# Two mixture-of-experts stages of a Trainium2 kernel: the last batch goes densely through all eight experts, the other seven stay dispatched

## The chip, the core and the metric

The program runs on one core of a Trainium2 chip. The metric is device time in microseconds (us) of one execution. Engines are TensorE (PE; its weight loads are PEld), VectorE (DVE), ScalarE (ACT), GpSimd (POOL) and SyncE (SP, which here only issues DMAs). DRAM and SBUF are joined by DMA; indirect DMAs, with one row index per partition, are issued by POOL.

## The reference

Input x is 8 batches of 512 rows of 128 features. Four residual steps follow each other, each on a layer norm of x: a local and a global attention (16 heads), a mixture of experts (MoE), a Mamba-like state-space mixer (head dimension 128, state 128), and the same MoE again:

```python
x = x + attn_a(layernorm(x)); x = x + ffn(layernorm(x))
x = x + attn_b(layernorm(x)); x = x + ffn(layernorm(x))

def ffn(inputs):                       # N = 4096 rows, E = 8 experts
    C = N // E
    probs = softmax(x @ Wr + br); gate = max(probs); idx = argmax(probs)
    mask = one_hot(idx, E)
    pos = cumsum(mask, axis=0) * mask                    # rank of a row in its expert
    mask = mask * (pos < C)                              # capacity 512
    combine = (gate * mask_flat * one_hot(idx, E))[..., None] * one_hot(pos, C)
    expert_in = einsum('nd,nec->ecd', x, combine)        # gate * x
    h = relu(expert_in @ W1 + b1); eo = h @ W2 + b2
    return einsum('ecd,nec->nd', eo, combine)
```

A row's rank runs over all 4096 rows in order, so a batch's positions need the counts of the batches before it; the last batch's positions are the last to be known.

## The kernel before

A batch c is 512 rows, as T = 4 tiles of 128 rows (partition) by 128 features. The five engines run their own programs in order and meet at semaphores; no scheduler reorders anything. x lives in SBUF as `x1`.

**Global attention** runs in slots u = 0..31 (batch c = u // 4, group g = u % 4), each of four parts k = 0..3. `slot_tasks(u)` (L396) lists side tasks that share one PSUM bank M, one after the other (semaphores `m_full`, `m_free`): mt (row maxima), ot, tt, dd (output transposes, their transpose, output projection and residual), and the router of the first MoE for the batch before: xt (transposes of the normed x), lg (logits), ps (positions). DVE adds `router_shift`, `router_pick` (the expert), `router_gate`; ACT an exponential; POOL the layer norm `ffn_norm`, the running counts `ffn_prefix` and `ffn_rows` (slot numbers, gated rows, four indirect scatters L809 into the DRAM buffer `slot_a`). The router of batch 7 can begin only after its `dd`; a final slot u = 32 with six parts holds ot, tt, dd, xt, lg, ps of batch 7.

**Experts of MoE 1**, `experts(0)` on PE (L2059) and `experts_n(0)` on ACT. When all scatters have landed, SP loads each expert's 512 slots (L572). Expert e is a pipeline: four transposes on PE (L2068), a copy on ACT (L1145), the hidden product on PE (L2076), relu on ACT (L1149), four output products on PE (L2084), bias and gate on DVE (L1636, L1638); SP stores the result to `slot_y` (L576). PE's order is transposes e, hidden e-1, outputs e-2. After the last store POOL gathers rows back into `x1` with an accumulating indirect DMA (L883): four of batch 0 and three of batch 1, and only then `norm_rs(0)` (L898), with which the mixer starts. The transposes of the mixer's weights (`setup_mamba`, L2050) stand on PE ahead of the experts.

**Mixer**, steps s = 0..9: step s projects and convolves batch s, finishes batch s-1, and routes batch s-2 for the second MoE (logits, pick, positions, gate, `ffn2_rows`, `ffn2_scatter` L856 into `slot_b`, each row with its own number and residual). Step 9 holds only the routing of batch 7.

**Experts of MoE 2**, `experts(1)`: the same pipeline from `slot_b` (SP L584), with bias, gate and residual on DVE (last L1814); POOL scatters each expert's four tiles straight to the output (L951): 32 indirect DMAs.

Each expert has one of `EQ` = 4 output tiles `n_ye`, so expert e waits for the store or scatters of expert e-4.

## Time and profile before

| | us |
|---|---|
| median of 3 runs | 1081.08 (1078.74 to 1084.15) |
| the profiled execution's own time | 1080.64 |
| its span, first to last instruction | 1078.9 |
| its mean granted TensorE clock | 0.858 of 2.4 GHz |

Busy over the span: PE 72%, DVE 71%, ACT 52%, POOL 51%. These shares mix stages with different limits. The profile's 40 slices of 27 us show where they drop: slices 24 and 25 (648 to 701 us), the dispatch of batch 7 and the gathers, and the last three (998 us on). A row of the trace gives the start, the duration, engine, line, operation and count; a row of the view by stretches gives each engine's busy time, the granted clock as a share of 2.4 GHz (0.50 is 1.2 GHz), and the DMA's share and rate.

### The profile page before, as it was taken

The numbers are of one execution on the slowest core, as the hardware profiler recorded it, in microseconds if no ns is written. First come the engines' busy times: TensorE is split into PE (matmuls) and PEld (weight loads), VectorE is DVE, ScalarE is ACT, GpSimd is POOL, SyncE is SP. The second block draws the span as 40 slices with busy tenths as digits, with TensorE's granted clock in tenths as the row PEclk, the third lists the DMA queues.
The fourth block names the chain that finished last, engine by engine and source line by source line (L and its number), as shares of the span: only waits on it lengthen the run. The fifth ranks groups of instructions, "written<-read, shape, count | busy, mean of one in ns | idle before, by whom it ended". The sixth has DMA issues, their size and how long they took to land. (4 is left out here: it accounts for less than half of the span.)

```text
span 1078.9 us, 15024 instructions
## 1 busy us (share of the span) xinstructions
PE 781.4 (72%) x4755; PEld 426.8 (40%) x4757; DVE 770.2 (71%) x1629; ACT 558.6 (52%) x1200; POOL 547.8 (51%) x860
## 2 busy tenths in 40 slices
PE   3865558769998888898998964457877778775260
PEld 2464456212232322222222232325665566664140
DVE  4889995448998888888899621367888988773050
ACT  2501104227887878787888842225556565462130
POOL 5577777202253746455462632241667666443255
PEclk9976688678999999999999975768889998787585
DMA  7082000052222222222100003310111011000220
GB/s 182 1 165 71 4 0 0 12 129 31 32 37 36 42 39 37 40 34 34 32 3 2 3 0 79 88 18 2 21 37 29 13 22 21 11 11 11 89 78 10
DMA packets 60186, 40.64 MB, mean 38 GB/s; under 512 B 9967, under 2 KB 58439, under 8 KB 60113
## 3 DMA queue, kind: packets, MB, share of 16 engines
q1 hardware_dynamic: 43696, 29.12, 13.2%
q10 hardware_dynamic: 8224, 6.34, 2.7%
q0 software_dynamic: 8192, 4.29, 2.4%
q8 instruction: 35, 0.57, 0.2%
q14 instruction: 39, 0.31, 0.1%
HBM read 15.51 MB, written 18.97 MB: 32 GB/s over the span
## 5 line engine op out<-in xcount | busy, mean ns | idle before, releaser
L1443 DVE TENSOR_REDUCE arena<-ps 128x1 f32<-128x512 f32 x512 | 322.0, 684 | 58.5 <-PE ps L1961 55.5
L1116 ACT ACTIVATE arena<-ps 128x512 f32<-128x512 f32 x512 | 276.4, 595 | 58.8 <-PE ps L1972 55.2
L1961 PE MATMUL ps<-arena 48*128 48x512 bf16 x512 | 165.4, 395 | 8.4 <-DVE arena L1443 6.7
L1972 PE MATMUL ps<-arena 51*128 51x512 bf16 x512 | 155.5, 386 | 9.9 <-DMA arena<-arena 7.4
L1983 PE MATMUL ps<-arena 128*32 128x512 f32 x1024 | 137.2, 608 | 4.1 <-ACT arena L1087 3.2
L1972 PEld LDWEIGHTS ps<-arena 51*128 51x128 bf16 x512 | 31.6, 94 | 147.9 <-ACT arena L1116 118.2
L1675 DVE SCALAR_TENSOR_TENSOR arena<-ps,arena 128x511 f32<-128x511 f32 (+2 forms) x96 | 71.3, 745 | 7.5 <-ACT arena L1203 5.3
L883 POOL DMA_INDIRECT x<-slot_y,arena x32 | 51.4, 1605 | 47.8 <-DMA slot_y<-arena 32.1
L1882 PE MATMUL ps<-arena,ident 128*128 128x128 f32 x512 | 62.4, 288 | 10.6 <-ACT arena L972 10.6
L1882 PEld LDWEIGHTS ps<-arena,ident 128*128 128x128 f32 x512 | 62.7, 205 | 14.2 <-DVE arena L462 11.1
L774 POOL TENSOR_TENSOR arena<-arena 128x8 bf16<-128x8 bf16 x48 | 9.6, 200 | 106.0 <-DVE arena L1496 103.3
L457 POOL TENSOR_TENSOR arena<-arena 128x1024 f32 (+1 forms) x20 | 55.7, 2783 | 12.8 <-DVE arena L1367 6.5
L462 POOL TENSOR_TENSOR arena<-arena 128x1024 f32<-128x1024 f32 x16 | 48.3, 3050 | 21.4 <-ACT arena L1006 21.4
L1006 ACT ACTIVATE arena<-arena 128x1024 f32<-128x1024 f32 x4 | 4.2, 1056 | 93.5 <-DVE arena L1392 93.5
L718 POOL TENSOR_SCALAR arena<-arena 128x16 bf16<-128x16 f32 x32 | 8.6, 268 | 84.6 <-DVE arena L1443 49.2
L1961 PEld LDWEIGHTS ps<-arena 48*128 48x128 bf16 x512 | 35.3, 94 | 38.1 <-DVE arena L1443 28.3
L462 DVE TENSOR_TENSOR arena<-arena 128x1024 f32<-128x1024 f32 x16 | 41.7, 2666 | 4.9 <-ACT arena L1006 4.9
L951 POOL DMA_INDIRECT out<-arena x32 | 31.6, 987 | 25.2 <-DVE arena L1814 15.7
L1203 ACT ACTIVATE arena<-ps,arena 128x512 f32<-128x512 f32 x32 | 24.9, 779 | 33.6 <-PE ps L2134 33.4
L1367 DVE TENSOR_REDUCE arena<-arena 128x128 f32<-128x1024 f32 x32 | 37.6, 1216 | 2.9 <-POOL arena L457 2.5
L856 POOL DMA_INDIRECT slot_b<-arena x32 | 32.3, 1010 | 13.9 <-issue 7.3
L809 POOL DMA_INDIRECT slot_a<-arena x32 | 32.3, 1008 | 13.8 <-issue 7.3
(288 smaller groups left out, 1717.6 us busy)
## 6 DMA issues: line engine op xcount, KB each, us to landing
arena<-arena SPq DMA_DIRECT2D x168, 64.0 KB
slot_b<-zeros ACTq DMA_DIRECT2D x1, 4128.0 KB, 27.9
arena<-slot_b SPq DMA_DIRECT2D x8, 516.0 KB, 7.1
slot_a<-zeros ACTq DMA_DIRECT2D x1, 2064.0 KB, 14.8
arena<-slot_a SPq DMA_DIRECT2D x8, 258.0 KB, 5.6
arena<-in_attn_a_x SPq DMA_DIRECT2D x8, 256.0 KB, 4.2
slot_y<-arena SPq DMA_DIRECT2D x8, 256.0 KB, 2.3
out<-x SPq DMA_DIRECT2D x8, 256.0 KB, 2.4
```

The costliest lines, as they stand in the source:

```text
L457: return eng.tensor_tensor(dst, q, k, ALU.mult)
L462: return eng.tensor_tensor(dst.rearrange("p c (h d) -> p c h d", h=H), vals, pr, ALU.mult)
L809: nc.gpsimd.indirect_dma_start(out=slot_a, out_offset=bass.IndirectOffsetOnAxis(ap=n_i4[p][:, t:t + 1], axis=0), in_=n_xg[p][:, t], in_off ...
L883: nc.gpsimd.indirect_dma_start(out=x1[:, T + b * T + t, :], out_offset=None, in_=slot_y, in_offset=bass.IndirectOffsetOnAxis(ap=n_gi[:, b ...
L1116: nc.scalar.activation(eb[q % 8][:], ps[:, ST + q % 3, :], ACT.Exp, scale=SCALE).then_inc(K["exp"], 1)
L1367: return nc.vector.tensor_reduce(sc[:, c].rearrange("p h c -> p c h"), src.rearrange("p c (h d) -> p c h d", h=H), AX.X, ALU.add)
L1443: nc.vector.tensor_reduce(mx[u % 2][:, k, h:h + 1], ps[:, SS + s % 3, :], AX.X, ALU.max).then_inc(K["max"], 1)
L1675: last = nc.vector.scalar_tensor_tensor(m_acc[:, c, j:], ps[:, (1 + c) % 3, 0:S - j], cw[:, c, k:k + 1], m_acc[:, c, j:], ALU.mult, ALU.add)
L1882: last = nc.tensor.matmul(ps[:, 4 + c // 4, c % 4 * P:(c % 4 + 1) * P], ident[:], src[:, x], start=x == 0, stop=x == NC - 1)
L1961: nc.tensor.matmul(ps[:, SS + s % 3, :], qpk[c % R][lo:lo + PROD, hp, k * P:(k + 1) * P], kpk[c % R][lo:lo + PROD, hp, :], start=True, sto ...
L1972: nc.tensor.matmul(ps[:, ST + q % 3, :], kpk[c % R][lo:lo + KA, hp, k * P:(k + 1) * P], qpk[c % R][lo:lo + KA, hp, :], start=True, stop=Tr ...
L1983: last = nc.tensor.matmul(ps[32 * j:32 * j + 32, PV, :], va[c % R][:, kt, g * NJ + j, :], eb[(NJ * n + j) % 8][:], start=kt == 0, stop=kt ...
```

## The change

The last batch is no longer scattered to slots. Its rows, times their gate, are transposed once and sent through all eight experts; DVE adds each expert's output to `x1`, scaled per row by gate if that row picked the expert and is within capacity, else zero. `b2` comes in once by a small product. The other seven batches are dispatched as before, and their experts are started when batch 6 is scattered; the router of batch 7 is interleaved with them.

- `slot_tasks`: in the last batch's slots the router of batch 6 moves two to three parts ahead; slot 32 loses xt, lg, ps.
- MoE 1: all routed experts, then all dense ones. PE does xt of batch 7 after item 2, lg after 3, ps after 5, `dense_start` after 8.
- The mixer's weight transposes move into slot 32.
- MoE 2: step 9 is gone. Items are R0 to R4, D0, D1, R5, D2, D3, R6, D4, D5, R7, D6, D7 (R routed, D dense); batch 7 is normed, routed and prepared between R0 and D0. SP stores the last batch with one plain DMA.
- The mixer's buffers are laid out so that slots can be loaded while batch 7 is finished; SP also waits for the last readers of the lower ones.
- Fetches of batch 7 (four gathers) and its eight scatters are gone.

```diff
+LAST = B - 1
+WORK = ([(ROUTED, e) for e in range(E)] + [(DENSE, e) for e in range(E)],
+        [(ROUTED, e) for e in range(5)] + [(DENSE, 0), (DENSE, 1), (ROUTED, 5), (DENSE, 2), (DENSE, 3), (ROUTED, 6), (DENSE, 4), (DENSE, 5),
+                                           (ROUTED, 7), (DENSE, 6), (DENSE, 7)])
...
-                todo += [[(3, "tt", c - 1)], [(0, "dd", c - 1)], [(3, "xt", c - 1)], [(0, "lg", c - 1), (3, "ps", c - 1)]][g]
+                if c < LAST:
+                    todo += [[(3, "tt", c - 1)], [(0, "dd", c - 1)], [(3, "xt", c - 1)], [(0, "lg", c - 1), (3, "ps", c - 1)]][g]
+                else:
+                    todo += [[(3, "tt", c - 1)], [(0, "dd", c - 1)], [(1, "xt", c - 1), (3, "lg", c - 1)], [(0, "ps", c - 1)]][g]
...
+            sp.wait_ge(K["n_ye"], len(WORK[0]) + WORK[1].index((DENSE, E - 1)) + 1)
+            sp.dma_start(out[LAST].rearrange("(t p) d -> p t d", p=P), x1[:, T + LAST * T:T + B * T]).then_inc(K["o_fill"], 16)
...
+                if e == 0:
+                    ffn2_prefix(LAST)
...
+            def gated_rows(f):
...
+                for t in range(T):
+                    last = nc.scalar.activation((n_xg, o_xg)[f][1][:, t, 0:D], n_xn[:, t], ACT.Copy, scale=n_gate[:, t:t + 1])
+                last.then_inc(K["n_routed" if f == 0 else "o_routed"], 1)
...
+                    if f == 0:
+                        if i == 2:
+                            evac_xt(LAST)
+                        if i == 5:
+                            router_exp(LAST)
+                        if i == 6:
+                            gated_rows(0)
+                        if i == 7:
+                            dense_in(0)
+                    else:
+                        if i == 1:
+                            ffn2_norm(LAST)
+                        if i == 3:
+                            ffn2_evac(LAST)
+                        if i == 4:
+                            ffn2_exp(LAST)
+                            gated_rows(1)
+                            dense_in(1)
...
+            def dense_output(f, i, e):
+
+                k = len(WORK[0]) * f + i
+                dve.wait_ge(K["n_y"], k + 1)
+                for t in range(T):
+                    xl = x1[:, T + LAST * T + t, :]
+                    last = nc.vector.scalar_tensor_tensor(xl, ps[:, 4 + k % 2, t * P:(t + 1) * P], d_s[:, t, e:e + 1], xl, ALU.mult, ALU.add)
...
+                    routed_output(e)
+                    if e == 1:
+                        ffn2_shift(LAST)
+                        ffn2_pick(LAST)
+                    if e == 2:
+                        ffn2_gate(LAST)
+                        dve.wait_ge(K["o_gate"], B)
+                        gate_of_experts()
...
+                def dense_start():
+
+                    pe.wait_ge(K["n_routed" if f == 0 else "o_routed"], B)
+                    for t in range(T):
+                        last = nc.tensor.transpose(ps[:, 6, t * P:(t + 1) * P], (n_xg, o_xg)[f][1][:, t, 0:D], ident[:])
+                    last.then_inc(K["d_pe"], 1)
+                    pe.wait_ge(K["d_dve"], f + 1)
+                    for t in range(T):
+                        last = nc.tensor.transpose(ps[0:E, 7, t * P:(t + 1) * P], d_s[:, t], ident[:])
+                    last.then_inc(K["d_pe"], 1)
+                    pe.wait_ge(K["n_w"], 48)
+                    pe.wait_ge(K["d_act"], 2 * f + 2)
+                    for t in range(T):
+                        last = nc.tensor.matmul(ps[:, 6, t * P:(t + 1) * P], d_sT[:, t * P:(t + 1) * P], d_b2, start=True, stop=True)
+                    last.then_inc(K["d_pe"], 1)
```

In the rows below, a line number belongs to the kernel that the row is of. **PE, from the last output projection of the attention (dd of batch 7) to expert 0 of MoE 1**, before:

```order
L1928 MATMUL ps<-woT_g,arena 128x128 [waits m_free]
L1928 MATMUL ps<-woT_g,arena 128x128 x3
L1934 MATMUL ps<-ident,arena 128x128 [waits n_xn,m_free]
L1934 MATMUL ps<-ident,arena 128x128 x3
L1939 MATMUL ps<-wr,arena 128x8 [waits m_free]
L1939 MATMUL ps<-wr,arena 128x8 x3
L1944 MATMUL ps<-arena,uptob 128x32 [waits n_pre,m_free]
L1945 MATMUL ps<-arena,onesb 128x32
L2050 MATMUL ps<-ident,arena 128x128 [waits mamba_w,m_free]
L2068 MATMUL ps<-ident,arena 128x128 [waits n_in0,n_w,mamba_wTs]
```

and with the change:

```order
L2050 MATMUL ps<-woT_g,arena 128x128 [waits m_free]
L2050 MATMUL ps<-woT_g,arena 128x128 x3
L2176 MATMUL ps<-ident,arena 128x128 [waits mamba_wTs] x2
L2191 MATMUL ps<-ident,arena 128x128 [waits n_in0,n_w,mamba_wTs]
L2191 MATMUL ps<-ident,arena 128x128 x3
```

Nothing of batch 7's router stands ahead of expert 0 any more; the mixer's weight transposes (L2176) stand between the attention's last tasks.

**PE, around the output products of R7 in MoE 1** with the change (before, these products, L2084, are followed at once by the mixer's first transposes, L2122):

```order
L2203 MATMUL ps<-arena 128x512 [waits n_hT,n_xeTs]
L2212 MATMUL ps<-arena 128x128 [waits n_ye,n_hT]
L2219 MATMUL ps<-ident,arena 128x128 [waits n_routed]
L2223 MATMUL ps<-ident,arena 8x128 [waits d_dve]
L2228 MATMUL ps<-arena 128x128 [waits d_act,n_w]
L2203 MATMUL ps<-arena 128x512 [waits n_hT,d_act]
L2212 MATMUL ps<-arena 128x128 [waits n_ye,n_hT]
```

The first two rows are the hidden product of R7 and the outputs of R6; the three of `dense_start` and the hidden product of D0 follow, and the last row is the outputs of R7: `dense_start` moved in ahead of them.

**POOL, from batch 7's last work in the mixer to the first output scatters of MoE 2**, before:

```order
L821 TENSOR_SCALAR arena<-arena 128x4 [waits pool_chain]
L822 TENSOR_TENSOR arena<-arena 128x4 [waits pool_chain]
L774 TENSOR_TENSOR arena<-arena 128x8 [waits o_one]
L856 DMA slot_b<-arena 4096x258 [waits o_row,o_routed]
L856 DMA slot_b<-arena 4096x258 x3
L951 DMA out<-arena 4096x128 [waits n_ye,o_fill]
L951 DMA out<-arena 4096x128 x3
```

and with the change:

```order
L851 TENSOR_SCALAR arena<-arena 128x4 [waits pool_chain]
L852 TENSOR_TENSOR arena<-arena 128x4 [waits pool_chain]
L980 DMA out<-arena 4096x128 [waits n_ye,o_fill]
L980 DMA out<-arena 4096x128 x3
L804 TENSOR_TENSOR arena<-arena 128x8 [waits o_one]
L980 DMA out<-arena 4096x128 [waits n_ye,o_pre]
L980 DMA out<-arena 4096x128 x3
```

The scatters into `slot_b` of batch 7 are gone, and its counts (L804) moved in between the output scatters of R0 and of R1.

## Rows read from the trace of the kernel before

**Rows 1.** Stretches in us: length, busy us (instructions) per engine, clock, DMA share, GB/s.

```profile
core 0: us, PE busy (x) PEld busy (x) DVE busy (x) ACT busy (x) POOL busy (x), PEclk, DMA share, GB/s
...
640.00:664.50 24.50, 5.53 (x23) 4.25 (x24) 5.09 (x26) 2.98 (x12) 9.44 (x20) 0.50 0.08 20
669.00:689.20 20.20, 17.55 (x101) 12.46 (x99) 10.98 (x16) 8.56 (x15) 0.00 (x0) 0.98 0.36 100
...
993.00:1020.40 27.40, 3.23 (x14) 2.63 (x14) 4.34 (x24) 2.99 (x7) 9.01 (x21) 0.50 0.13 39
...
1030.30:1043.00 12.70, 11.71 (x68) 8.24 (x66) 9.44 (x22) 5.84 (x10) 9.23 (x9) 1.00 0.02 2
```

**Rows 2.** Timeline of POOL, 631 to 706: start, duration, line, operation [idle before].

```profile
631.96 0.23 POOL L784 TENSOR_SCALAR arena<-arena 128x4 f32<-128x4 f32 x1 [0.97 <-POOL arena L780]
...
639.83 0.98 POOL L809 DMA_INDIRECT slot_a<-arena  x1 [0.30 <-issue]
...
648.99 0.76 POOL L774 TENSOR_TENSOR arena<-arena 128x8 bf16<-128x8 bf16 x3 [6.74 <-DVE arena L1496]
...
659.34 0.97 POOL L809 DMA_INDIRECT slot_a<-arena  x1 [0.30 <-issue]
692.38 1.66 POOL L883 DMA_INDIRECT x<-slot_y,arena  x1 [32.07 <-DMA slot_y<-arena]
...
705.30 0.24 POOL L898 TENSOR_SCALAR arena<-arena 128x4 f32<-128x4 f32 x1
```

**Rows 3.** Timeline of PE (matmuls), 622 to 687.

```profile
622.04 1.06 PE L1939 MATMUL ps<-wr,arena 128*128 128x8 f32 x8
...
635.97 2.08 PE L1928 MATMUL ps<-woT_g,arena 128*128 128x128 f32 x8 [0.69 <-ACT arena L1072]
...
664.53 1.08 PE L2068 MATMUL ps<-ident,arena 128*128 128x128 f32 x4 [11.78 <-DMA arena<-slot_a]
...
674.17 0.60 PE L2068 MATMUL ps<-ident,arena 128*128 128x128 f32 x4
674.70 1.13 PE L2076 MATMUL ps<-arena 128*128 128x512 f32 x2
675.67 1.05 PE L2084 MATMUL ps<-arena 128*128 128x128 f32 x8
676.56 0.60 PE L2068 MATMUL ps<-ident,arena 128*128 128x128 f32 x4
...
685.23 2.10 PE L2084 MATMUL ps<-arena 128*128 128x128 f32 x16
```

**Rows 4.** Timeline of DVE (router of batch 7, then a residual of the mixer).

```profile
647.39 0.19 DVE L1477 TENSOR_TENSOR arena<-ps,br 128x32 f32<-128x32 f32 x1 [3.83 <-PE ps L1939]
...
648.72 0.19 DVE L1496 TENSOR_TENSOR arena<-arena 128x32 bf16<-128x32 f32 x1
...
993.01 1.12 DVE L1759 SCALAR_TENSOR_TENSOR x<-ps,arena,x 128x128 f32<-128x128 f32 x4 [7.09 <-PE ps L2229]
```

**Rows 5.** Timeline of ACT, step 8 of the mixer.

```profile
968.42 1.65 ACT L1173 ACTIVATE arena<-x,arena 128x128 f32<-128x128 f32 x4 [1.14 <-POOL arena L822]
```

**Rows 6.** Timeline of POOL, 987 to the end.

```profile
987.07 0.97 POOL L856 DMA_INDIRECT slot_b<-arena  x1 [0.31 <-issue]
...
1014.48 0.97 POOL L856 DMA_INDIRECT slot_b<-arena  x1 [0.30 <-issue]
1031.19 0.97 POOL L951 DMA_INDIRECT out<-arena  x1 [15.74 <-DVE arena L1814]
...
1071.24 0.97 POOL L951 DMA_INDIRECT out<-arena  x1 [0.30 <-issue]
```

**Rows 7.** Timeline of PE, 989 to 1047.

```profile
989.19 3.78 PE L2229 MATMUL ps<-arena 128*128 128x128 f32 x16 [2.13 <-ACT arena L1259]
...
1020.42 1.12 PE L2068 MATMUL ps<-ident,arena 128*128 128x128 f32 x4 [14.74 <-DMA arena<-slot_b]
...
1045.32 1.92 PE L2084 MATMUL ps<-arena 128*128 128x128 f32 x8 [2.94 <-DVE arena L1814]
```

More of the change, by code:

```diff
@@ L870, in _ @@
                     ffn_norm(c - 1)
-                if g == 3 and c >= 1:
+                if c >= 1 and g == (3 if c < LAST else 2):
                     ffn_prefix(c - 1)
@@ L925, in _ @@
             fetch(1, range(T - 1))
-            for s in range(B + 2):
+            for s in range(B + 1):
                 if once(s):
@@ L932, in _ @@
                     ffn2_prefix(s - 2)
-                if once(s + 1):
+                if s + 1 < LAST:
                     fetch(s + 1, (T - 1,))
@@ L941, in _ @@
                     out_bias(s)
-                if once(s + 2):
+                if s + 2 < LAST:
                     fetch(s + 2, range(T - 1))
@@ L1106, in slot @@
                 c, g = divmod(u, NG)
-                for k in range(T if u < NU else T + 2):
+                for k in range(T if u < NU else 3):
                     if 0 <= u < NU:
@@ L1280, in _ @@
             act.wait_ge(K["m_cw"], 2)
-            for s in range(B + 2):
+            for s in range(B + 1):
                 now, old = once(s), once(s - 1)
@@ L1313, in _ @@
                     conv_tanh(s, 3)
-                if old:
+                if once(s - 1) and s - 1 < LAST:
                     ffn2_norm(s - 1)
@@ L1317, in _ @@
                     decay_matrix(s)
-                if old:
+                if once(s - 1) and s - 1 < LAST:
                     ffn2_evac(s - 1)
@@ L1544, in _ @@
                 slot(u)
-            router_gate(B - 2)
             normalise(NU - 1)
@@ L1764, in _ @@
             norm_stats(0)
-            for s in range(B + 2):
+            for s in range(B + 1):
                 now, old = once(s), once(s - 1)
@@ L1803, in _, with routed_output @@
                     norm_stats(s + 1)
-            for e in range(E):
+            def routed_output(e):
                 q = e % EQ
@@ new lines, in experts @@
+                for i in range(len(WORK[f]) + 2):
+                    if i < len(WORK[f]) and WORK[f][i][0] == ROUTED:
+                        transposes_n(WORK[f][i][1])
+                    if 1 <= i <= len(WORK[f]):
+                        hidden_n(i - 1)
+                    if i >= 2:
+                        outputs_n(i - 2)
+                    if f == 0:
+                        if i == 2:
+                            pe.wait_ge(K["m_free"], M_AT["xt", LAST])
+                            ffn_transposes(LAST)
+                        if i == 3:
+                            pe.wait_ge(K["m_free"], M_AT["lg", LAST])
+                            ffn_logits(LAST)
+                        if i == 5:
+                            pe.wait_ge(K["m_free"], M_AT["ps", LAST])
+                            ffn_positions(LAST)
+                        if i == 8:
+                            dense_start()
+                    else:
+                        if i == 3:
+                            ffn2_transposes(LAST)
+                        if i == 4:
+                            ffn2_logits(LAST)
+                        if i == 5:
+                            ffn2_positions(LAST)
+                            dense_start()
@@ L2232, in _ @@
             pe.wait_ge(K["m_const"], 1)
-            for s in range(B + 2):
+            for s in range(B + 1):
                 now, old = once(s), once(s - 1)
@@ L2269, in _ @@
                     b_times_c(s)
-                if old:
+                if old and s - 1 < LAST:
                     ffn2_transposes(s - 1)
```

237 lines of the change are left out of this document (149 added, 88 removed).

## The prediction

> **What bounds the kernel now.** I read the share of each engine first, saw no engine above 72%, and so went to the 40 slices, then to the view by stretches where the slices are thin, and last to the timelines of POOL and PE there. The view by stretches shows three kinds of time. From 640 to 664.5 us no engine is busy for even half of it: PE 5.53 and DVE 5.09 of 24.5 us [rows 1]. That is the router of batch 7 and its scatters, a serial chain with nothing beside it. From 669 to 689.2 PE is the bound of the experts, 17.55 of 20.2 us at a granted clock of 0.98 [rows 1]. From 993 to 1020.4, the same serial chain for the second MoE, PE is busy 3.23 of 27.4 us at 0.50 [rows 1]. After it POOL's output scatters set the end: 32 of them, starts from 1031.19 to 1071.24, one per (1071.24 - 1031.19) / 31 = 1.29 us, though each is shown busy for 0.97 [rows 6]. The Trainium skill, Perfetto Trace Analysis, section GPSIMD Engine Instruction, says to time such instructions by start-to-start spacing and not by duration; the rows agree, for 32 times 0.97 = 31 us would not reach from 1031.19 to the last start.
>
> The change takes both serial chains off the path, and lays new work onto the pipelines behind them. I cost it as four moves.
>
> **1. MoE 1 starts earlier.** Two things must be ready for expert 0.
>
> The slots: batch 6 must be scattered. Now its logits start at 622.04 [rows 3], and POOL's first operation of `ffn_rows(6)` at 631.96 [rows 2], since pick, positions and gate are spread over slot 31. In the changed slots the logits move to the end of slot 30, about 620.5 by the spacing of the parts, and shift and pick follow at once, 648.72 + 0.19 - 647.39 = 1.52 us [rows 4]. POOL's counts take 0.76 [rows 2], positions and gate about 1.2 more with their waits. That gives POOL a start near 626, 6.0 us before 631.96. The last scatter then ends at 639.83 + 0.98 - 6.0 = 634.8 [rows 2]. From the end of the last scatter to expert 0 on PE it takes 664.53 - (659.34 + 0.97) = 4.2 us [rows 2, 3], so slots are there at 639.0.
>
> PE: the output projection ends at 635.97 + 2.08 = 638.05 [rows 3]. The transposes of normed rows that now sit behind the maxima in part 1 of slot 30 make PE wait for a copy on ACT and ACT for PE, which I put at 1 us (bounds 0 and 2). The nine weight transposes, at 1.08 / 4 = 0.27 us each cold [rows 3], partly fill waits for DVE and ACT; the last two and their copies stand after the projection, about 1 us. So PE is free at about 640.0, and this is later than the slots. MoE 1 starts at 640.0 (639 to 642) instead of 664.53: **-24.5 us**.
>
> The layer norm and the gate of batch 7 are hidden. DVE finishes the norm near 644.6, and PE asks for it after item 2, at least 7 us after the start. The mixer's constants on DVE are in the same gap.
>
> **2. What is queued in front of the last routed output of MoE 1.** PE is the bound there, so every insertion counts until R7's outputs: transposes of batch 7 0.6, logits 1.06 [rows 3] with a wait of 0.5 for the ACT copy before them, positions 0.2, a late copy of R7's rows on ACT, behind four gated rows of 1.65 [rows 5], of which I count 1.2, `dense_start` 3.0 (transposes 0.6, two copies on ACT at 8.56 / 15 = 0.57 each [rows 1] with hand-overs, the b2 product 1.0), and the hidden product of D0 at 675.67 - 674.70 = 0.97 [rows 3]. Sum **+7.5 us** (5.5 to 12). R7's outputs now end 685.23 + 2.10 - 664.53 = 22.8 us after the start [rows 3]; then 30.3. From that end to POOL's first gather are 692.38 - 687.33 = 5.05 us, and to `norm_rs(0)` another 705.30 - 692.38 = 12.92, seven gathers [rows 2]. So the mixer starts at 640.0 + 30.3 + 18.0 = 688.3.
>
> The eight dense experts run under the store and the gathers. A routed expert costs PE 676.56 - 674.17 = 2.39 us; without transposes it is 676.56 - 674.70 = 1.86 [rows 3]. DVE's four accumulating operations are like the mixer's residual, 1.12 for four [rows 4], below 1.86. Eight make 14.9 us on PE, 1.3 on DVE behind the last: the end is 640.0 + 30.3 + 14.9 + 1.3 = 686.5, and the statistics of batch 0, which DVE can only do after them, end about 1.25 later, 687.8. `norm_rs(0)` waits for them too, at 688.3. The cover is thin, 0.5 us: if the dense experts take longer, all of it is seen. Net of 1 and 2: **-17.0 us**.
>
> **3. The mixer.** Steps 0 to 8 keep their instructions. Four gathers of batch 7 leave POOL, which waits for DVE in the mixer rather than the other way round; I count nothing (0 to -2).
>
> **4. MoE 2 starts at batch 6's scatters.** They end at 987.07 + 0.97 = 988.04, batch 7's at 1014.48 + 0.97 = 1015.45 [rows 6]. From there to expert 0 are 1020.42 - 1015.45 = 4.97 us [rows 6, 7]. 988.04 + 4.97 = 993.0, and PE's output projection of batch 7 ends at 989.19 + 3.78 = 992.97 [rows 7]: two conditions at one time. So 993.0 instead of 1020.42: **-27.4 us**. Batch 7's own row norm needs the residual at 993.01 + 1.12 [rows 4], and is wanted on ACT only after R1.
>
> Behind it, POOL remains the bound if it is never starved. It takes R0's four scatters, then waits for the counts of batch 7: ACT's norm (1.65 [rows 5]) delays R2's copy and with it R1's outputs by 1.8 us; then come batch 7's transposes, R4's transposes, R3's hidden product, the logits, and on DVE 1.52 for shift and pick [rows 4]. I get `o_one` 8.1 us after R0's output, the counts 1 us later, and the fifth scatter at 9.85 instead of 6.0: **+3.85 us**. This is the price of `ffn2_prefix(LAST)` with R1 to R7's 28 scatters queued behind it. Later, PE waits in `dense_start` about 4 us for gate, gated rows and copies. POOL has R1 to R3 in stock, 15 us, in that time. Then two dense experts and a routed one take PE 2 x 1.86 + 2.39 = 6.1 us, and POOL asks for one routed expert per 4 x 1.29 = 5.2, so three groups eat 2.8 us of the stock. R7 comes 1.5 us early at full clock and about 1.3 late if each restart is at 1.2 GHz for some us. I take **+1.3** (0 to 5). The row at 1045.32, 1.92 us after a wait of 2.94 where the stretch before it ran at 1.00 [rows 1, 7], shows that such waits cost clock here. The plain store of the last batch ends before POOL does.
>
> Sum: -24.5 + 7.5 - 27.4 + 3.85 + 1.3 = **-39.25 us**. Against the profiled execution's 1080.64 (span 1078.9, and 1.74 around it), this is 1041.4. The median of the runs shown is 0.44 above that execution; I don't correct for it.
>
> **Rivals.**
>
> *A, more waits than I see* (25 in 100). ACT, DVE and PE now interleave router and experts in fixed order; in both stages a late gate holds ACT at the gated rows and PE behind it. With insertions of 12 instead of 7.5, and the wait for `o_one` 3 us longer and R7 5 us late, it is +4.5 + 3 + 3.7 = +11: 1052. For it: five hand-overs between engines of which no row shows the new order.
>
> *B, dense experts at 1.2 GHz* (10 in 100). Cold products take 1.92 instead of about 1 [rows 7], so a dense expert takes 3.5 and a routed one 4.6. MoE 1: 8 x 1.64 - 0.5 = +12.6. MoE 2: three groups of 11.6 instead of 6.1, +16.5, less the 1.3 counted: +15.2. Together 1069. Against it: the same products ran at 0.98 in 669 to 689.2 [rows 1], and the dense ones leave shorter gaps. The Trainium skill, TensorE: Matmul & The Clock Gate, section HAM oscillation, describes bursts of matmuls between waits that each start on the slow clock again; by that rule B would be the forecast if every group waited.
>
> *C, faster* (15 in 100). PE is busy from 989 on when MoE 2 starts, and the clock is up earlier by some 2 us; the start of MoE 1 is at 639, with insertions of 5.5; no starving at the end. -1 - 2 - 2 - 1.3 = -6: 1035.
>
> *D, slower than before* (3 in 100). If a dense expert doesn't pipeline but passes from PE to ACT, back to PE and to DVE before the next one's outputs, because two PSUM banks and `n_ye` chain them, an expert takes x us: MoE 1 pays 8 (x - 1.86) - 0.5 and MoE 2 six of them before R7, 6 (x - 1.86) - 1.5. It is slower than before from 14 (x - 1.86) - 2 = 39, that is x = 4.8. As an estimate, hidden product and hand-over 1.2, relu 0.7, outputs 1.0, DVE 1.3 in series are 4.2 at full clock and about 6 at half: 1097 at 6. Against it: the routed pipeline, with the same two banks, holds 2.39.
>
> *E, the change doesn't do what it says* (2 in 100): SP's slot loads wait for another of the semaphores added ahead of them, and the second chain stays. The last readers named there are done before the last output projection begins in the timeline; then MoE 1 gains 17.0 and MoE 2 pays its 5.15 for nothing, 1069.
>
> **The numbers.** The forecast itself has 45 in 100, within 1037 to 1047. With C below and A above, the range of 8 in 10 is 1033 to 1056; B, D, E and the outer part of C and A are left out. A measurement can tell 0.5%, 5.4 us, from no change. Only D is slower; no case lies within 0.5% but the edge of D. Faster 0.95, same 0.02, slower 0.03.
>
> **What would show it.** Expert 0 of MoE 1 at 640; the last routed output's gather at 675; `norm_rs(0)` at 688 and not held by DVE; the mixer's length unchanged; expert 0 of MoE 2 on PE right behind the mixer's last output projection; a gap of about 4 us between POOL's fourth and fifth output scatter and none after; the granted clock at 1.0 through the dense experts. Wrong would be: a gap before R5, R6 or R7's scatters of more than 3 us, DVE's dense work ending after the gathers by more than 2, or an attention end later than 640.

## The result, and the profile after

The changed kernel takes **1043.29 us** (median of 4 runs, 1034.52 to 1046.44) against 1080.41 for the kernel before in the same comparison (4 runs, 1078.74 to 1084.15): ratio 0.964, 95% interval 0.958 to 0.970. Its profiled execution took 1043.92 us, its span 1042.0, at a mean granted clock of 0.895. PE is now busy for 78% of the span, DVE 76%, ACT 55%, POOL 51%. The forecast was 1041.4.

Where POOL and PE stood idle together before, PE is now busy for 72% to 90% of each stretch below. The view by stretches, columns as in [rows 1]:

```profile
core 0: us, PE busy (x) PEld busy (x) DVE busy (x) ACT busy (x) POOL busy (x), PEclk, DMA share, GB/s
...
647.00:667.20 20.20, 17.43 (x112) 13.14 (x111) 11.87 (x27) 10.57 (x21) 0.61 (x3) 1.00 0.32 89
670.20:684.90 14.70, 13.25 (x78) 9.66 (x76) 10.99 (x35) 4.82 (x7) 8.05 (x6) 1.00 0.22 38
...
818.00:830.00 12.00, 9.81 (x34) 7.16 (x33) 8.39 (x20) 4.74 (x12) 3.90 (x6) 0.72 0.05 7
979.30:988.50 9.20, 6.65 (x34) 4.46 (x34) 4.91 (x19) 4.50 (x10) 1.73 (x4) 0.95 1.03 331
999.00:1008.00 9.00, 7.90 (x32) 6.08 (x33) 2.86 (x7) 1.99 (x4) 6.86 (x8) 0.62 0.11 32
```

The first line is the pipeline of MoE 1 with the router of batch 7 inside it: PE 17.43 us of 20.2 at 1.00, where the 24.5 us with the router of batch 7 alone had 5.53. The second is the dense experts under the gathers, at 1.00. The third and the fifth are two of the places where PE had waited and then ran at half clock for a while ("cold" below means at half clock); the fourth is the start of MoE 2. They are not the only ones: the clock falls for some us in every step of the mixer, in the kernel before too, whose three steps from 771.07 to 870.46 had 0.85, 0.95 and 0.90.

PE, timeline (start, duration, line, operation, and the idle time before it in brackets):

```profile
640.51 1.16 PE L2050 MATMUL ps<-woT_g,arena 128*128 128x128 f32 x8 [0.32 <-ACT arena L1103]
...
642.50 1.12 PE L2191 MATMUL ps<-ident,arena 128*128 128x128 f32 x8 [0.61 <-ACT arena L1227]
...
669.09 1.05 PE L2212 MATMUL ps<-arena 128*128 128x128 f32 x8
669.98 1.02 PE L2203 MATMUL ps<-arena 128*128 128x512 f32 x2
...
671.73 1.02 PE L2203 MATMUL ps<-arena 128*128 128x512 f32 x2
...
817.47 0.66 PE L2267 MATMUL ps<-ident,arena 128*128 128x128 f32 x4 [0.71 <-ACT arena L1241]
820.31 1.11 PE L2286 MATMUL ps<-ident,arena 128*128 128x128 f32 x4 [2.19 <-DVE arena L1773]
...
822.78 2.91 PE L2358 MATMUL ps<-arena 128*128 128x256 f32 x6
825.49 1.55 PE L2298 MATMUL ps<-arena 128*128 128x512 f32 x2
...
975.73 3.78 PE L2393 MATMUL ps<-arena 128*128 128x128 f32 x16 [1.96 <-ACT arena L1327]
979.30 1.45 PE L2191 MATMUL ps<-ident,arena 128*128 128x128 f32 x8
...
999.29 0.66 PE L2219 MATMUL ps<-ident,arena 128*128 128x128 f32 x4 [3.23 <-ACT arena L1179]
...
1001.19 2.04 PE L2228 MATMUL ps<-arena 8*128 8x128 f32 x8 [0.81 <-ACT arena L1187]
1003.16 2.08 PE L2203 MATMUL ps<-arena 128*128 128x512 f32 x2
1005.03 1.92 PE L2212 MATMUL ps<-arena 128*128 128x128 f32 x8
```

The attention's last projection ends at 640.51 + 1.16 = 641.67 and expert 0 starts at 642.50, at full clock: eight transposes take 1.12, where four took 1.08 in [rows 3]. R7's outputs end at 670.14. The mixer's batch at 820 and the dense work of MoE 2 at 999 come after waits of 2.19 and 3.23 us. Expert 0 of MoE 2 starts as the projection ends (975.73 + 3.78).

POOL, the same view, answering to [rows 2] and [rows 6]:

```profile
637.02 0.97 POOL L839 DMA_INDIRECT slot_a<-arena  x1 [0.31 <-issue]
...
675.33 1.70 POOL L912 DMA_INDIRECT x<-slot_y,arena  x1 [20.62 <-DMA slot_y<-arena]
...
686.66 1.55 POOL L912 DMA_INDIRECT x<-slot_y,arena  x1 [0.30 <-issue]
687.72 0.79 POOL L927 TENSOR_SCALAR arena<-arena 128x4 f32<-128x4 f32 x1
688.60 1.05 POOL L928 TENSOR_TENSOR arena<-arena,halfneg 128x4 f32<-128x4 f32 x1
...
988.57 1.10 POOL L980 DMA_INDIRECT out<-arena  x1 [4.45 <-DVE arena L1922]
...
992.73 0.97 POOL L980 DMA_INDIRECT out<-arena  x1 [0.30 <-issue]
995.04 0.76 POOL L804 TENSOR_TENSOR arena<-arena 128x8 bf16<-128x8 bf16 x3 [1.34 <-DVE arena L1564]
996.93 1.25 POOL L980 DMA_INDIRECT out<-arena  x1 [1.14 <-issue]
...
1029.56 0.97 POOL L980 DMA_INDIRECT out<-arena  x1 [0.77 <-issue]
...
1033.40 0.97 POOL L980 DMA_INDIRECT out<-arena  x1 [0.30 <-issue]
```

The last scatter into `slot_a` ends at 638.0, 3.7 us before PE's projection does. With the 4.2 us from the last scatter to expert 0 of [rows 2, 3], an estimate, the slots would be there at 642.2, only 0.3 us before expert 0, for which PE waited for ACT's copy of the mixer's weights (L1227). First gather 675.33, `norm_rs(0)` at 687.72. The fifth output scatter starts 4.20 us after the fourth, and the counts (L804) stand in that gap; before R7's there is 0.77 us, of which 0.30 is the usual gap.

DVE, the same view:

```profile
682.54 2.34 DVE L1727 SCALAR_TENSOR_TENSOR x<-ps,arena,x 128x128 f32<-128x128 f32 x8 [0.63 <-PE ps L2212]
684.97 0.87 DVE L1760 BATCH_NORM_STATS2 arena<-x 128x6 f32<-128x128 f32 x4
685.88 0.38 DVE L1763 BATCH_NORM_AGGREGATE arena<-arena 128x2 f32<-128x6 f32 x4
...
996.61 0.69 DVE L1922 TENSOR_TENSOR arena<-arena 128x512 f32<-128x512 f32 x1
```

The last two dense outputs end at 684.88 and the statistics of batch 0 at 686.26, 1.5 us before POOL asks for them.

All kernels of this study are compared by the same marks, read from their POOL and PE timelines, in us: the start of expert 0 in MoE 1; from there to the second operation of `norm_rs(0)`; from there to expert 0 of MoE 2; from there to the first output scatter; from the first to the last of the 32.

| kernel | median or one time | expert 0 | to norm | mixer | to scatter | scatters |
|---|---|---|---|---|---|---|
| before | 1080.41 | 664.53 | 41.1 | 314.8 | 10.8 | 40.1 |
| changed | 1043.29 | 642.50 | 46.1 | 290.7 | 9.3 | 44.8 |
| e1_same | 1042.87 | 642.22 | 46.1 | 291.4 | 9.3 | 45.4 |
| e2_one_dense_moe1 | 1047.15 (one) | 645.03 | 45.9 | 291.4 | 9.3 | 45.1 |
| e3_two_dense_moe2 | 1036.29 (one) | 638.53 | 46.1 | 288.5 | 9.3 | 43.4 |
| e4_moe1_only | 1065.47 | 638.40 | 46.1 | 320.0 | 10.9 | 39.9 |
| f1_start_behind_r7 | 1035.56 (one) | 636.68 | 43.6 | 289.9 | 9.3 | 45.6 |
| f2_counts_on_dve | 1043.84 (one) | 641.90 | 46.1 | 290.5 | 9.3 | 45.5 |
| f3_all_three | 1031.83 | 636.89 | 42.5 | 291.5 | 9.3 | 42.8 |
| f4_pe_filled | 1039.94 | 642.97 | 47.0 | 284.6 | 9.4 | 44.6 |
| g1_same_again | 1043.30 | 642.88 | 46.0 | 290.6 | 9.3 | 45.4 |
| g2_filled_again | 1038.72 | 641.28 | 46.9 | 286.7 | 9.3 | 44.8 |
| g3_all_and_filled | 1032.36 | 645.26 | 41.1 | 284.2 | 9.5 | 43.5 |

Two things are to be seen at once. The start of expert 0 lies anywhere from 636.7 to 645.3 though all changed kernels have the same attention ahead of it, so one execution's total says little below 5 us, and the stages must be compared by their own lengths. And these repeat to a few tenths where the edit doesn't touch them, with two exceptions: the mixer, and the 0.9 us that f4 and g2 take longer to the norm. There R7's store landed later (first gather 33.7 us after expert 0 instead of 32.8).

### The profile page after: what moved, and what is told of

Its sections match the earlier page's. It is cut to its first block and busy times, and to the rows that moved or that the text cites. A ratio compares the mean times of both kernels' runs of the same rounds, so it can differ in the third digit from the quotient of the medians.

```text
span 1042.0 us, 15529 instructions
## 1 busy us (share of the span) xinstructions
PE 808.1 (78%) x4947; PEld 447.0 (43%) x4949; DVE 789.8 (76%) x1699; ACT 572.3 (55%) x1227; POOL 530.5 (51%) x828
## 5 line engine op out<-in xcount | busy, mean ns | idle before, releaser
L912 POOL DMA_INDIRECT x<-slot_y,arena x28 | 45.0, 1607 | 34.1 <-DMA slot_y<-arena 20.6
L804 POOL TENSOR_TENSOR arena<-arena 128x8 bf16<-128x8 bf16 x48 | 9.6, 201 | 96.4 <-DVE arena L1564 93.7
L1200 ACT ACTIVATE arena<-ps,arena 128x512 f32<-128x512 f32 x32 | 22.0, 688 | 45.0 <-PE ps L2203 45.0
L1271 ACT ACTIVATE arena<-ps,arena 128x512 f32<-128x512 f32 x32 | 25.0, 780 | 34.6 <-PE ps L2298 34.4
L2212 PEld LDWEIGHTS ps<-arena 128*128 128x128 f32 x256 | 34.3, 196 | 16.0 <-issue 14.9
L2105 PEld LDWEIGHTS ps<-arena 128*32 128x32 f32 x1024 | 20.2, 108 | 48.6 <-ACT arena L1147 18.8
```

The costliest lines, as they stand in the source:

```text
L912: nc.gpsimd.indirect_dma_start(out=x1[:, T + b * T + t, :], out_offset=None, in_=slot_y, in_offset=bass.IndirectOffsetOnAxis(ap=n_gi[:, b ...
L2105: last = nc.tensor.matmul(ps[32 * j:32 * j + 32, PV, :], va[c % R][:, kt, g * NJ + j, :], eb[(NJ * n + j) % 8][:], start=kt == 0, stop=kt ...
L2212: last = nc.tensor.matmul(ps[:, 4 + k % 2, t * P:(t + 1) * P], n_hT[k % 2][:, t * P:(t + 1) * P], n_w[:, e, 1], start=True, stop=True)
```

## The experiments

**Do the two stages add up, and how does the kernel vary?** e1 is the changed kernel unedited; e4 has the change in MoE 1 alone.

> The changed kernel once more, nothing edited, for a second profile. Theory: the stretches that differ from the kernel before outside the two expert stages (attention 3.1 us later at slot 30, one step of the mixer 3.0 us longer where PE's granted clock fell to 0.50) are not part of the change but of where the clock happens to fall; then another execution has other such steps, and the spread of the runs (1034.5 to 1046.4) is made of them: attention offset anywhere from 0 to 4 us, mixer steps of 33.1 and 36. Rival: the change causes them (another instruction order ahead of a matmul group), then both stand at the same places again, with the same size to 0.3 us. Either way expert 0 of MoE 1 to the pow of norm_rs(0) 46.1 +- 1.7 us, first to last output scatter 44.8 +- 1.0.

> MoE 1 as changed, MoE 2 dispatched for all eight batches as before (ten mixer steps, all scatters). Theory: the two stages add up; MoE 1 alone gives 17 us less its start's chance of clock: 1061 us, 1056 to 1066, ratio to before 0.982 (0.977 to 0.987), and the stretch from the last step of the mixer to the end looks like before: expert 0 of MoE 2 about 27 us behind the last output projection, scatters 40 us. Rival: the stages don't add (the second gives most, or MoE 1 only moves the wait into the mixer): 1072 or more.

```diff
-        [(ROUTED, e) for e in range(5)] + [(DENSE, 0), (DENSE, 1), (ROUTED, 5), (DENSE, 2), (DENSE, 3), (ROUTED, 6), (DENSE, 4), (DENSE, 5),
-                                           (ROUTED, 7), (DENSE, 6), (DENSE, 7)])
+        [(ROUTED, e) for e in range(E)])
...
-            for s in range(B + 1):
+            for s in range(B + 2):
...
-                if e == 0:
-                    ffn2_prefix(LAST)
```

Measured: e1 1042.87 (1038.96 to 1047.41), ratio 0.961 (0.957 to 0.965); e4 1065.47 (1062.20 to 1071.90), ratio 0.984 (0.979 to 0.989). The attention's offset repeated (expert 0 at 642.22, in the first execution at 642.50), as the rival had it; the long steps of the mixer stand at other places, as the theory had it. MoE 1 gives 1.6% of 1083 us, 17.7 us, and the rest of the change 2.3%, 24.5 us, within the intervals of some 5 us. The steps had -17.0 and -27.4 + 3.85 + 1.3 = -22.25. In e4 the second serial chain stands where it stood; POOL's timeline:

```profile
998.45 0.98 POOL L883 DMA_INDIRECT slot_b<-arena  x1 [0.30 <-issue]
```

From the end of batch 7's last scatter to expert 0 (1004.42) are 5.0 us, as before, and from the first to the last output scatter 39.9: the length of the scatters is the second stage's doing.

**Is the dense work of MoE 1 hidden?** e2 leaves out seven of its eight dense experts.

> In MoE 1 the last batch goes only through expert 0 of the dense pass; seven dense experts are left out (the rows of the last batch of the other experts then lack their first MoE). Theory: the dense pass is hidden under the store and seven gathers, so expert 0 to norm_rs(0) stays at 46.1 +- 0.7 us and the time at 1043 +- 6. Rival: DVE's dense work and the statistics behind it set the mixer's start; then it falls, by up to 7 x 1.75 = 12 us if the gathers could follow, and by 1 to 3 at least.

```diff
-WORK = ([(ROUTED, e) for e in range(E)] + [(DENSE, e) for e in range(E)],
+WORK = ([(ROUTED, e) for e in range(E)] + [(DENSE, 0)],
```

Measured: from expert 0 to the norm 45.9 us with one dense expert, 46.1 with eight. POOL's timeline ends the stretch in both:

```profile
688.99 1.55 POOL L912 DMA_INDIRECT x<-slot_y,arena  x1 [0.30 <-issue]
690.05 0.79 POOL L927 TENSOR_SCALAR arena<-arena 128x4 f32<-128x4 f32 x1
```

The seventh gather and the norm directly behind it are those of the changed kernel (686.66, 687.72), shifted by 2.33. In this order the dense experts of MoE 1 cost nothing.

**What does the dense work of MoE 2 cost?** e3 leaves out six of the eight there.

> In MoE 2 only the dense experts 0 and 7 are left, in the order R0 to R4, D0, R5, R6, R7, D7; six are left out (rows of the last batch that picked another expert lack their second MoE). Theory: POOL's scatters set the end, starved for about 0.5 us before R7 only: first to last output scatter 44.3 instead of 44.8 us, plus or minus 0.5. Rival: the dense work on DVE slows POOL or starves it more than the rows show; then the stretch comes down to 31 x 1.28 + 2.8 = 42.5.

```diff
-        [(ROUTED, e) for e in range(5)] + [(DENSE, 0), (DENSE, 1), (ROUTED, 5), (DENSE, 2), (DENSE, 3), (ROUTED, 6), (DENSE, 4), (DENSE, 5),
-                                           (ROUTED, 7), (DENSE, 6), (DENSE, 7)])
+        [(ROUTED, e) for e in range(5)] + [(DENSE, 0), (ROUTED, 5), (ROUTED, 6), (ROUTED, 7), (DENSE, 7)])
```

```profile
982.42 1.09 POOL L979 DMA_INDIRECT out<-arena  x1 [4.49 <-DVE arena L1921]
...
990.78 1.25 POOL L979 DMA_INDIRECT out<-arena  x1 [1.14 <-issue]
...
1025.82 0.98 POOL L979 DMA_INDIRECT out<-arena  x1 [0.30 <-issue]
```

Measured: 43.4 us from the first to the last scatter, against 44.8 and 45.4 with all eight, so six dense experts cost 1.4 to 2.0 us, more than the 0.5 us shown as waiting and less than the rival's 2.3. The fifth scatter comes 8.36 us after the first, as with the change, so the wait for the counts isn't theirs. From the fifth to the last there are 35.04 us here and 36.47 with the change; 0.47 of that is the wait before R7, the rest is mostly in scatters that are themselves longer (last section).

**Can the insertion ahead of R7's outputs go?** In f1 the gated rows go one item later on ACT, and `dense_start` with D0's hidden product goes behind R7's outputs.

> MoE 1: the gated rows on ACT, the preparation of the dense pass and D0's hidden product come behind R7's outputs instead of ahead of them. Theory: they are what stands ahead of the gathers, and DVE's dense work is covered by only 1.5 us: expert 0 to first gather falls from 32.8 to 27.4 us (28 +- 1), but the mixer's first step is then held by DVE's dense outputs and statistics, expert 0 to pow of norm_rs(0) 44.7 +- 0.7 instead of 46.1. Rival, gathers alone decide: it falls by the whole 5.4 to 40.7.

```diff
-                        if i == 6:
-                            gated_rows(0)
                         if i == 7:
+                            gated_rows(0)
                             dense_in(0)
...
-                    if 1 <= i <= len(WORK[f]):
+                    if 1 <= i <= len(WORK[f]) and (f, i) != (0, 9):
                         hidden_n(i - 1)
...
-                        if i == 8:
+                        if i == 9:
                             dense_start()
+                            hidden_n(8)
```

```profile
665.89 1.70 POOL L912 DMA_INDIRECT x<-slot_y,arena  x1 [17.00 <-DMA slot_y<-arena]
...
679.93 0.25 POOL L927 TENSOR_SCALAR arena<-arena 128x4 f32<-128x4 f32 x1 [1.17 <-DVE arena L1762]
```

Measured: the gather starts 29.2 us after expert 0 instead of 32.8, but the norm only 2.5 us earlier (43.6 after expert 0, where 44.7 +- 0.7 was expected and the rival had 40.7). The row at 679.93 names the reason, a wait of 1.17 us for DVE L1762, the statistics: the cover of 1.5 us is used up, and the dense work comes onto the path. The step to the gather was expected at 27.4. PE did its part (R7's outputs end 22.8 us after expert 0, as before), but the store took longer: 6.4 us from those outputs to the gather, against 5.2 with the change and 5.05 before. In g3, with the same order on PE, it is 5.1 again, and in f4, with the order of the change, 6.1; so about 1.3 us of this do not come from the order.

**Is it the counts that hold the fifth scatter?** f2 does batch 7's counts on DVE, behind the pick, instead of on POOL.

> MoE 2: the running counts of the last batch are made on DVE behind the pick, three additions, and POOL goes from R0's to R1's scatters without a wait. Theory A, POOL's own queue decides the end: the gap between the fourth and fifth scatter falls from 4.2 to 1.3 us and first to last scatter from 45.1 to 42.2. Theory B, by the profile of the second run of the unchanged kernel R7's output, ready 40.6 us behind the first scatter, already holds POOL: the gap goes, but a wait of 3 to 4.5 us appears ahead of R7's scatters and first to last stays at 45.3 +- 0.7. I expect B.

```diff
-                if e == 0:
-                    ffn2_prefix(LAST)
...
                         ffn2_pick(LAST)
+                        dve.wait_ge(K["o_one"], B)
+                        p = LAST % 2
+                        for t in range(T - 1):
+                            last = nc.vector.tensor_tensor(n_pre[p][:, t + 1], n_pre[p][:, t], n_one[:, t], ALU.add)
+                            if t < T - 2:
+                                do(last)
+                        last.then_inc(K["o_pre"], 1)
```

```profile
993.21 0.99 POOL L980 DMA_INDIRECT out<-arena  x1 [0.30 <-issue]
...
1010.39 0.97 POOL L980 DMA_INDIRECT out<-arena  x1 [1.70 <-DVE arena L1920]
...
1016.73 0.97 POOL L980 DMA_INDIRECT out<-arena  x1 [1.53 <-DVE arena L1920]
...
1023.06 0.97 POOL L980 DMA_INDIRECT out<-arena  x1 [1.53 <-DVE arena L1920]
```

Measured: the fifth scatter comes 5.43 us after the first instead of 8.36, so the counts were the cause of that gap. The sum of the scatters stayed at 45.5. POOL, now early, waits 1.2 to 1.4 us beyond the usual 0.30 before R4, which stands behind `dense_start`, and before R5, R6 and R7: with two dense experts between routed ones, the others deliver a routed expert each 6.3 us (1010.39 to 1016.73 to 1023.06), and POOL wants one each 5.1. The wait moved, and nothing was won: with the change POOL's own lateness had hidden it. This is the expected theory B, but for the place: four waits of 1.2 to 1.4 us instead of one of 3 to 4.5 ahead of R7.

**All three.** f3 joins f1 and f2, does the statistics of batch 0 between dense outputs, and puts one dense expert instead of two between the last routed ones.

> The edit of the first run of this set, with the statistics of batch 0 ahead of DVE's last two dense outputs; the counts on DVE; and in MoE 2 the order R0 to R4, D0, R5, D1, R6, D2, R7, D3 to D7, so that three dense experts fewer stand ahead of R7. Theory: expert 0 to the pow 40.9 +- 1 us (gathers decide), first to last output scatter 41.5 +- 0.8 (POOL's queue decides), the end 4.5 + 3.6 us earlier than the change: 1035 us (1031 to 1039), ratio to before 0.956 +- 0.004. Rival for MoE 1: PE is busy with dense experts until 41 us after expert 0, so the mixer's norm isn't reached on DVE before and only 2 to 3 us come out: then PE's first transposes of the mixer stand at 45 us instead of 48.4 after expert 0, not at 43.

```diff
+        [(ROUTED, e) for e in range(5)] + [(DENSE, 0), (ROUTED, 5), (DENSE, 1), (ROUTED, 6), (DENSE, 2), (ROUTED, 7)] + [(DENSE, e) for e in range(3, E)])
...
                     dense_output(0, i, e)
+                    if e == 5:
+                        norm_stats(0)
...
-            norm_stats(0)
             for s in range(B + 1):
```

```profile
677.47 1.55 POOL L911 DMA_INDIRECT x<-slot_y,arena  x1 [0.30 <-issue]
678.52 0.80 POOL L926 TENSOR_SCALAR arena<-arena 128x4 f32<-128x4 f32 x1
```

Measured: **1031.83 us** (1025.19 to 1035.78), ratio 0.953 (0.949 to 0.957), better than both kernels. The norm follows the seventh gather without a wait (677.47, 678.52), 42.5 us after expert 0 instead of 46.1; the scatters take 42.8 instead of 44.8 to 45.4. These two make 5.6 to 6.2 us, where 8.1 were expected of the edits: 40.9 +- 1 to the norm and 41.5 +- 0.8 for the scatters were both missed. R7's store took long again, as in f1 (g3, with the same edits and the short store, has 41.1 to the norm), and a wait of 1.67 us is left before R4. The median is nevertheless 11 us below that of e1 and 3 below the forecast of 1035; these other 5 us are not placed, and that part is luck: the profiled execution of f3 has its expert 0 5.6 us earlier, ahead of every edit. The cleaner figure comes from g2 and g3 below, which differ by these edits alone and ran on one chip: 1038.72 and 1032.36, 6.4 us.

**Where do the mixer's long steps come from?** In the changed kernel one step is 36.2 us and its neighbours 33.1; in e1 two others are (36.1 and 36.7). Each of these has a PE wait of 2.2 to 2.3 us ahead of the normed batch, with cold matmuls behind it (820.31 above). f4 lets PE do ten spare transposes before it waits.

> The change, with ten more transposes of the identity on PE ahead of the wait for each mixer step's normed rows (steps 1 to 7; they write a PSUM bank that is free and overwritten next). Theory: the long steps of the mixer (36.1 and 36.8 us instead of 33.1, at other places in each execution) come from PE idling about 2 us there and running the products behind at 0.50. Filled, PE idles less, and the long steps go: all steps 33.1 +- 0.5, the sum of the seven 3 to 7 us less, the time 1038 +- 4. Rival: the idle time has nothing to do with it, or ten transposes at the slow clock (2.7 us) only delay the real ones: steps of 33.5 to 34 throughout or long ones still there, time 1043 to 1048.

```diff
-                pe.wait_ge(K["m_xn"], b + 1)
                 if b:
                     pe.wait_ge(K["m_zg"], 4 * (b - 1) + 2)
+                    for t in range(10):
+                        nc.tensor.transpose(ps[:, 0, 0:P], ident[:], ident[:])
+                pe.wait_ge(K["m_xn"], b + 1)
```

```profile
819.56 1.25 PE L2285 MATMUL ps<-ident 128*128 128x128 f32 x10
821.92 0.66 PE L2288 MATMUL ps<-ident,arena 128*128 128x128 f32 x4 [1.10 <-DVE arena L1773]
...
823.23 1.54 PE L2360 MATMUL ps<-arena 128*128 128x256 f32 x6
```

Measured: the same place of the mixer, with 1.10 us of wait instead of 2.19, goes on at full clock: the six 128x256 products take 1.54 us instead of 2.91. No step exceeds 33.7, where all nine profiled executions of changed kernels without the fill have one of 34.8 or more. The mixer is 284.6 us instead of 290.7, but the median, 1039.94 (ratio 0.960, 0.956 to 0.964), could not be told from e1's. So both ran again on one chip, with f3's edits joined to the fill as a third.

> The changed kernel, unedited, on one chip with its filled form and with the filled form of the three edits. Both theories: 1043 us, ratio 0.961 +- 0.004, and in its profile at least one step of the mixer of 36 us or more among steps of 33.1.

> The changed kernel with ten spare transposes ahead of PE's wait for the normed batch in each mixer step, as before. Theory (the spare work keeps the clock up and saves about one long step of 3.0 to 3.7 us in each execution): 3 us under the unedited kernel of the same chip (2 to 5), ratio 0.958, no step over 34. Rival (the long steps go, but the ten transposes hold PE as much elsewhere, and the lower median of the first time was another chip's): within 1.5 us of the unedited kernel, ratio 0.961.

> The three edits (start of the dense work behind R7's outputs and the statistics between dense experts; counts on DVE; one dense expert between the last routed ones of MoE 2) and the spare transposes together. Theory: the gains add, 1032 - 3 = 1029 us, ratio 0.950 +- 0.004, no mixer step over 34. Rival: 1032, ratio 0.953.

Measured: g1 1043.30 (1040.20 to 1044.70), ratio 0.963 (0.959 to 0.966); g2 1038.72 (1028.57 to 1042.76), ratio 0.958 (0.953 to 0.962). The 4.6 us between them agree with the theory, their intervals overlap, and every profiled execution has the shorter mixer (284.6, 286.7 and 284.2 with the fill, 288.5 to 291.5 without). g3 took 1032.36 (1028.58 to 1035.85), ratio 0.953 (0.949 to 0.957), where 1029 was expected: the same as f3, though its mixer is 7.3 us shorter in the profile. Its profiled execution started expert 0 8.4 us later than f3's, and the view by stretches, in the local attention where neither kernel has an edit, shows it behind already; f3, then g3:

```profile
240.00:270.00 30.00, 28.87 (x189) 8.04 (x188) 25.34 (x42) 24.31 (x48) 9.27 (x18) 0.92 0.19 28
```

```profile
240.00:270.00 30.00, 23.60 (x136) 6.26 (x136) 19.72 (x33) 18.50 (x36) 4.63 (x9) 0.77 0.26 36
```

In the same 30 us f3 has put 189 matmuls through PE and g3 136, at 0.92 and 0.77: they are at different places of the program. Whether the fill is worth anything on top of f3 stays open; six runs of each don't part them.

## Why the prediction was right, and where it missed

The median lies 1.9 us above the forecast and inside its range; the profiled execution, 1043.92, lies 2.5 above. By the steps:

**1, start of MoE 1: -24.5; measured -22.0.** The mechanism held, if narrowly: 0.83 us after PE's projection (ends 641.67) expert 0 runs, and the slots came an estimated 0.3 us before it, where the prediction had 1.0. The attention was 3.07 us later than in the profiled execution of before, already ahead of the first task that was moved (maxima of slot 31 on PE at 618.04 instead of 614.97). Net of that the step gave -25.1. Whether the offset is chance is open: e1 and g1 start expert 0 at the same time to 0.4 us, and e3, e4, f1 and f3, with the same attention, 4 to 6 us earlier. The "attention end later than 640" that the prediction named as a sign of error did occur, by this offset.

**2, insertions: +7.5; measured +5.0.** This term was mis-sized. R7's outputs end 27.6 us after expert 0, not 30.3, mostly because the start was costed from a cold one in [rows 3], and PE came to it at full clock: the first outputs start 4.7 us after expert 0, and 6.35 in the trace before. The gated rows took 1.27 rather than 1.65:

```profile
661.57 1.27 ACT L1179 ACTIVATE arena<-arena 128x128 f32<-128x128 f32 x4
```

The thin cover was 1.5 us instead of 0.5, mainly since a dense expert takes 1.75 us (669.98 to 671.73) and not 1.86. The offset of step 1 and the error here, 2.5 us each, cancel by luck: the second operation of `norm_rs(0)`, the mark of the table, is 17.02 us earlier, and the forecast was 17.0. Its first operation, which the prediction put at 688.3, came at 687.72.

**3, the mixer unchanged: missed, by +3.3.** The failed step is "I count nothing (0 to -2)". Measured by the marks, expert 0 of MoE 2 starts 290.7 us after the norm where the forecast's terms make 314.8 - 27.4 = 287.4. One step of 36.2, the one with the cold matmuls at 820.31, is 3.1 of it, and the last step between two norms has 0.7 more. The kernel before is not free of this: it has one such place in its execution, behind its last norm, where no mark cuts a step off. PE, timeline of the kernel before:

```profile
936.98 1.12 PE L2122 MATMUL ps<-ident,arena 128*128 128x128 f32 x4 [2.31 <-DVE arena L1666]
...
939.45 2.91 PE L2194 MATMUL ps<-arena 128*128 128x256 f32 x6
```

The forecast took over the stretch of before with this one place in it; the changed kernels without the fill have one to three. e4, whose mixer does the same steps as before, is 5.2 us longer in it (320.0 against 314.8). That the change brings more of them is likely by this count, but it is not shown: there is one execution of before, and where they fall differs between g1, e1 and the first execution.

**4, MoE 2: -27.4, +3.85, +1.3.** Expert 0 starts right behind the last output projection, as named. The first scatter follows after 9.3 instead of 10.8 us, and the granted clock over this stretch was 0.95 instead of 0.79 (1020.42 to 1031.19 before): the element of rival C, 1.5 us. The fifth scatter is +2.8 later than before relative to the first instead of +3.85; f2 shows that it is the counts. From the fifth to the last are 36.47 us instead of 34.46, +2.0 instead of +1.3: 0.47 of waiting for R7, and the rest longer scatters, which the prediction did not have. +4.8 together, forecast +5.15.

**The end.** From the end of the last scatter to the end of the span are 7.65 us instead of 6.67, +1.0. All kernels whose last batch is stored with one plain DMA show it and e4 does not; the cause was not tried.

Misses in sum: +3.3 - 1.5 - 0.4 + 1.0 = +2.4 of span. That the total lies so near is in part luck: misses of 0.4 to 3.3 us stand on both sides of it.

**The rivals.** A (more waits) did not come: 5.0 of insertions, no gap over 3 us before R5 to R7. B (dense experts at 1.2 GHz) holds for one burst alone: b2 products 2.04, hidden 2.08, outputs 1.92 us from 1001 to 1007, then full clock. The Trainium skill, TensorE: Matmul & The Clock Gate, section HAM oscillation, describes bursts of matmuls between DMA waits longer than themselves, each of which starts on the slow clock. Here there is half clock behind the waits of 2.19 and 3.23 us, and none behind the wait of 0.61 us at 642.50, where the clock stayed at 1.00. Of C only the earlier clock in MoE 2 came. D fell with the 1.75 us of a dense expert, where it needed 4.8. E fell with the two starts: both chains are gone from the path.

## What to carry to other kernels

Where a serial chain of the last batch holds everything behind it, giving that batch dense work on engines that would wait anyway can remove the chain; its price is what it puts in front of somebody's last input, so look for the last item that a DMA or a scatter queue waits for and put the new work behind it. A wait that is removed inside a chain with stock (f2) moves to the next thin place, so the supply rate behind it should be changed in the same edit (f3 does both; the new order was not run alone). Compare stages by their own lengths between marks when a common prefix varies by more than the gain.

## What the runs showed of the hardware, beyond what was expected

**A scatter that starts while DVE reads two SBUF inputs is longer.** An indirect scatter on POOL takes 0.97 us, but 8 of the 32 here take 1.09 to 1.47, and the queue behind shifts by as much: 1.83 us in sum, 0.49 before, 0.33 in e4. One of the 8 is the first after POOL had been idle. At the start of each of the other seven, and of none of the remaining 24, a DVE `TENSOR_TENSOR` (128x512, 0.69 us) with both inputs in SBUF was under way. The excess follows what was left of it: L1922 runs from 996.61 to 997.30, 0.37 us into the scatter of 996.93, which takes 0.28 more; the scatter of 1020.82 had 0.62 of such an operation ahead of it and takes 0.50 more, that of 999.77 0.24 and 0.12. Where the operation starts after the scatter, as at 1007.78 behind the scatter of 1007.55, the scatter is not longer. The 416 output scatters of all thirteen profiled executions say the same. In 55 cases such an operation had begun at least 0.07 us before and had 0.2 us or more left, and each of these scatters is longer by what was left less 0.08 to 0.13 us. In 8 cases it had begun 0.03 us before or less, with 0.72 left, and none of them is longer. The Trainium skill, SBUF — State Buffer, section Who interferes with whom, says that a DVE instruction with two SBUF inputs contends with a GpSimd instruction that reads SBUF, and that the order of issue decides which of the two is blocked; the rows agree (the scatter's row numbers lie in SBUF). Where the section infers that a `tensor_tensor` does not hold up a DMA that GpSimd issues, these rows speak against it. No run took the DVE operation away alone.

**Short waits can cost clock, but their length alone does not tell.** In the mixer, a PE wait of 2.19 us was followed by about 5 us of half-rate matmuls (820.31 to 825.49); with 1.10 us of wait in the same place there were none, and the steps of all three executions with the fill have none there. But in the same execution a wait of 2.23 us ahead of the normed batch at 721.32 was followed by full clock (six 128x256 products in 1.53 us), and in f2 one of 1.48 us was followed by half clock. PE, timeline of f2:

```profile
753.43 0.66 PE L2291 MATMUL ps<-ident,arena 128*128 128x128 f32 x4 [1.48 <-DVE arena L1771]
...
755.05 2.90 PE L2363 MATMUL ps<-arena 128*128 128x256 f32 x6
```

Nor is it the clock of the whole step: before's step from 771.07 had 0.85 and took 33.1 us, the long one from 820.31 had 0.82 and took 36.2. What the long steps have in common is that these products ran at half clock. Where the long steps fall differs between executions of one kernel, and with it 1.7 to 3.7 us each.

**One prefix, several lengths.** Twelve profiled executions of the same attention reach expert 0 from 636.7 to 645.3 us. The three of the unedited changed kernel lie within 0.7 us (642.22 to 642.88), so it is not settled how much of this belongs to the execution and how much to the kernel that was built. In the two compared above the difference exists before 270 us, with the granted clock apart; what starts it is open.
